# The loop over the tiles written out as a straight program, in a gated-scan and ternary block

## Chip, cores, metric

One core of one Trainium2 chip. The metric is the device time of one execution, in microseconds (us). The engines are TensorE (PE; its weight loads are PEld), VectorE (DVE), ScalarE (ACT), GpSimd (POOL) and SyncE (SP, which only issues DMAs here). Each runs its own instruction stream, and they meet only through semaphores.

## The reference

The input is x (2 sequences of 8192 rows, 512 wide, f32). Two layers follow, each of the form x + layernorm(f(layernorm(x))):

```
# layer 1: a gated linear scan along the sequence
xn    = layernorm(layernorm(x)) * ln_w + ln_b
alpha = sigmoid(xn @ W_alpha.T + b_alpha)
u     = xn @ W_B.T + b_B
h[t]  = alpha[t] * h[t-1] + u[t]
y     = h @ W_C.T + b_C + D * layernorm(x)
x     = x + layernorm(y)
# layer 2: ternary weights, activations rounded to 4 bits
xh    = layernorm(x) @ Hadamard(512)
xq    = round(xh / scale) * scale          # scale = max|xh| of the row / 7
x     = x + layernorm(xq @ ternary(weight).T)
```

## The kernel before

The 16384 rows are cut into 128 tiles of 128 rows. Four tiles of one sequence make a group of 512 rows, for which the projections are done with the state on the partitions: for each block of 128 states, 12 matmuls of 128x512 make UU (the scan's input) and 12 make AL (its gate). DVE runs the scan over the 512 columns of a block (line 384, tile hf), with the last column of the same block's earlier group of that sequence as its start. Twelve more matmuls read the state out into YY for one tile (line 561); 8 of 128x128 make the Hadamard product XH (line 597) from zT, and 4 of 128x512 the ternary product FF (line 573) from qT. zT, qT and the projections' input nT come out of transposing DMAs that SP issues.

The work is a software pipeline by hand. In beat s every engine does, in a fixed order, the step of tile s that is due: statistics of tile s on DVE, its normalisation one beat later, a projection of block s-5, a scan of s-6, a readout of s-9, the residual of s-10, the Hadamard product of s-12, the rounding of s-13, the ternary product of s-14, the output of s-15, its store in s-16. Each step waits for counts of semaphores that the steps before it raise once per tile (wait(), which is line 176), and each engine has its own function beat(k0, s), in which k0 is the tile at which a round of 16 beats begins.

beats() (lines 186 to 194) sets the rounds. Round 0 is written out with k0 = 0, and in it prepare(s) puts the preparation of the weights between the beats. A loop on each engine follows, in which k0 is a register that runs over 16, 32, ... 112: 7 passes of 16 beats, 6 returns to its first instruction. In it each count to wait for and each address in HBM is k0 plus a constant. The 16 beats (17 on SP) that empty the pipeline are written out with k0 = 128. UU, AL, XH and TB are one bank of PSUM each, so PE's projection UU of a block waits for the scan of the block before it, and the reduction over XH (line 368, amx) is the first instruction of DVE's beat.

Of the kernel before, what the change touches and what calls it, by code (L numbers as in the profile page):

```python
# [42 lines left out]
ROUND_BEATS = 16  # L43


def gated_scan_ternary_block(nc, x, Wa, ba, WB, bB, WC, bC, D, lw, lb, FW, ident, signs, out):
# [3 lines left out]
    TILES = B * T // P  # L50
# [7 lines left out]
    with ExitStack() as ctx:  # L58
# [6 lines left out]
        def sem(name):  # L65
            return ctx.enter_context(nc.semaphore(name))
# [77 lines left out]
        def turned(n):  # L144
# [15 lines left out]
         sig_done, uev_done, scan_done, hhi_done, hlo_done, dx_done, Y_done, yev_done, bny_done, aggy_done,  # L160
         ty_done, powy_done, x1_done, shy_done, shifted_done, sqz_done, tz_done, zs_done, bf1_done,
         bf2_done, hi2_done, lo2_done, XH_done, amax_done, step_done, recip_done, q_done, q16_done, F_done,
         fev_done, bnf_done, aggf_done, tf_done, shf_done, shift_done, final_done, q_begun, n_begun, z_begun) = [sem(n) for n in (
            "lw_loaded", "ident_loaded", "row_loaded", "d_loaded", "wc_loaded", "fw_loaded", "memset_done", "prep_v",
            "wl_done", "w_scaled", "w_turned", "w_hi", "w_lo", "wlb_done", "sums_done", "norms_done", "top_done",
            "wc_hi", "bnx_done", "aggx_done", "tx_done", "pows_done", "nbx_done", "er_done", "gr_done",
# [1 line left out]
            "hhi_done", "hlo_done", "dx_done", "Y_done", "yev_done", "bny_done", "aggy_done", "ty_done",  # L168
            "powy_done", "x1_done", "shy_done", "shifted_done", "sqz_done", "tz_done",             "zs_done", "bf1_done", "bf2_done", "hi2_done", "lo2_done", "XH_done", "amax_done", "step_done",
            "recip_done", "q_done", "q16_done", "F_done", "fev_done", "bnf_done", "aggf_done", "tf_done", "shf_done",  # L170
            "shift_done", "final_done", "q_begun", "n_begun", "z_begun")]

        def wait(eng, s, count):

            if not isinstance(count, int) or count > 0:
                eng.wait_ge(s, count)

        def live(k0, tile):

            return not isinstance(k0, int) or 0 <= k0 + tile < TILES  # L180
# [4 lines left out]

        def beats(eng, beat, last=LAST):

            for s in range(ROUND_BEATS):
                beat(0, s)
            with eng.Fori(ROUND_BEATS, TILES - ROUND_BEATS + 1, ROUND_BEATS) as k0:  # L190
                for s in range(ROUND_BEATS):
                    beat(k0, s)
            for s in range(last):
                beat(TILES, s)

        def rows(k0, n):

            half = n // (2 * G)
            return (n // G) % 2, k0 * (P // 2) + half * GT + (n % G) * P
# [9 lines left out]
        def _(dve):  # L209
# [154 lines left out]
            def beat(k0, s):  # L364
# [110 lines left out]
                if first(k0):  # L475
                    prepare(s)

            beats(dve, beat)


        @block.tensor
        def _(pe):
# [82 lines left out]
            def beat(k0, s):  # L565
# [35 lines left out]
                if first(k0):  # L601
                    prepare(s)

            beats(pe, beat)


        @block.scalar
        def _(act):
# [92 lines left out]
            def beat(k0, s):  # L701
# [61 lines left out]
                if first(k0):  # L763
                    prepare(s)

            beats(act, beat)


# [99 lines left out]
        @block.sync  # L868
        def _(sp):
            def load(k0, n):  # L870
                b, t0 = rows(k0, n)

                wait(sp, final_done, k0 + n - XS + 1)
                sp.dma_start(xt[:, n % XS, :], x[b, bass.ds(t0, P), :]).then_inc(x_loaded[n % XS], 16)

            def row(v):
                return v.rearrange("(a d) -> a d", a=1).broadcast_to([P, DM])

            load(0, 0)
            sp.dma_start(lwb, row(lw)).then_inc(lw_loaded, 16)  # L880
            for j in range(2):
                sp.dma_start(Wa_raw[:, j, :], Wa[j * P:(j + 1) * P, :]).then_inc(wa_loaded[j], 16)
            sp.dma_start(I128[:, :], ident[:, :]).then_inc(ident_loaded, 16)
            load(0, 1)
            for j in range(2, C):
                sp.dma_start(Wa_raw[:, j, :], Wa[j * P:(j + 1) * P, :]).then_inc(wa_loaded[j], 16)
            sp.dma_start(Dbc[:, :], row(D)).then_inc(d_loaded, 16)
            sp.dma_start(lbb, row(lb)).then_inc(row_loaded, 16)
            sp.dma_start(ba_c, ba.rearrange("(j p) -> p j", p=P), allow_slow_non_contiguous=True).then_inc(row_loaded, 16)
            sp.dma_start(bB_c, bB.rearrange("(j p) -> p j", p=P), allow_slow_non_contiguous=True).then_inc(row_loaded, 16)  # L890
            load(0, 2)
            for j in range(C):
                sp.dma_start(WB_raw[:, j, :], WB[j * P:(j + 1) * P, :]).then_inc(wb_loaded[j], 16)
            for n in range(3, C + 2):
                load(0, n)
            sp.dma_start(WC_raw[:, :, :], WC.rearrange("(j p) d -> p j d", p=P)).then_inc(wc_loaded, 16)
            sp.dma_start(bCb[:, :], row(bC)).then_inc(wc_loaded, 16)
            sp.dma_start(FW_raw[:, :, :], FW.rearrange("(j p) d -> p j d", p=P)).then_inc(fw_loaded, 16)
            for n in range(C + 2, 2 * C):
                load(0, n)  # L900
            sp.dma_start(S128[:, :], signs[:, :]).then_inc(fw_loaded, 16)

            def beat(k0, s):
                t, z, q, n = s - 1, s - 12, s - 13, s - 16
                b_in, t_in = rows(k0, s)
                if live(k0, s) and not (isinstance(k0, int) and k0 + s < 2 * C):
                    if isinstance(k0, int) and k0 + s == XS - 2 * C:
                        sp.wait_ge(w_turned, C)
                    if isinstance(k0, int) and k0 + s == XS - C:
                        sp.wait_ge(prep_v, ready["WC"])  # L910
                    wait(sp, final_done, k0 + s - XS + 1)
                    sp.dma_start(xt[:, s % XS, :], x[b_in, bass.ds(t_in, P), :]).then_inc(x_loaded[s % XS], 16)
                if live(k0, n):
                    b, t0 = rows(k0, n)
                    wait(sp, final_done, k0 + n + 1)
                    sp.dma_start(out[b, bass.ds(t0, P), :], ob[:, n % OS, :]).then_inc(stored[n % OS], 16)
                if live(k0, z):
                    wait(sp, lo2_done, k0 + z + 1)
                    sp.sem_inc(z_begun, 1)
                    sp.dma_start_transpose(zT[:, z % 2, :, :, :].rearrange("p h c t -> p (h c) t"),  # L920
                                           z16[:, z % 2, :, :].rearrange("p h d -> p (h d)")).then_inc(z_turned[z % 2], 16)
                if live(k0, q):
                    wait(sp, q16_done, k0 + q + 1)
                    sp.sem_inc(q_begun, 1)
                    sp.dma_start_transpose(qT[:, q % 2, :].rearrange("p (c t) -> p c t", c=C),
                                           q16[:, q % 2, :]).then_inc(q_turned[q % 2], 16)
                if live(k0, t):
                    par, i = (t // G) % 2, t % G
                    wait(sp, lo1_done, k0 + t + 1)
                    sp.sem_inc(n_begun, 1)  # L930
                    sp.dma_start_transpose(nT[:, par, :, :, i * P:(i + 1) * P].rearrange("p h c t -> p (h c) t"),
                                           n16[:, t % 2, :, :].rearrange("p h d -> p (h d)")).then_inc(n_turned[t % 2], 16)

            beats(sp, beat, 17)
            for n in range(OS):
                sp.wait_ge(stored[n], 16 * TILES // OS + 16)
# [27 lines left out]
```

## Time and profile before

| | |
|---|---|
| three runs | 1333.31, 1333.36, 1335.47 us, median 1333.36 |
| profiled execution | 1332.98 us, of which its span is 1331.2 |
| busy share of the span | PE 92%, DVE 90%, POOL 79%, ACT 77%; PE's weight loads 44% |
| mean granted clock of PE | 0.971 |
| DMA | 157.39 MB, mean 118 GB/s |

Shares are of the span from the first to the last instruction; the 1.8 us by which the execution is longer lie around it. An engine that waits for a semaphore is idle. Register arithmetic, branches, semaphore instructions and the issue of DMAs don't count as busy.

### The profile page before, as it was taken

Reading aid. Unit: us, or ns where it says so; the run is one execution under the profiler, and the core shown is the slowest. Engines: PE = TensorE matmul, PEld = TensorE weight load, DVE = VectorE, ACT = ScalarE, POOL = GpSimd, SP = SyncE. Lnnn points to the kernel's source line nnn. Section 1 sums busy time; section 2 is a strip of 40 time slices with the busy share of each in tenths; the row PEclk is TensorE's granted clock in tenths of the full one; section 3 lists DMA queues with packets and bytes.
Section 4 is the critical chain, followed back from the end, with each engine's and each line's share of the span. In section 5 each row is a group of like instructions: output and inputs, shape, how many; then the busy total and the mean of one; then the engine's idle time right before and its main releaser. Section 6 shows DMA issues by size and latency. Waiting matters only on the chain.

```text
span 1331.2 us, 24365 instructions
## 1 busy us (share of the span) xinstructions
PE 1220.3 (92%) x6280; PEld 585.3 (44%) x6344; DVE 1193.2 (90%) x3273; ACT 1018.8 (77%) x1715; POOL 1045.0 (79%) x1198
## 2 busy tenths in 40 slices
PE   2259999999999999999999999999999999999963
PEld 2124444444444444444444444444444444444421
DVE  4375899998999999998999989998999989999886
ACT  3435788887888778887888878887888878888663
POOL 5556888887888878887888878887888878888652
PEclk9679999999999999999999999999999999999986
DMA  7012566655556555555555555555555555555333
GB/s 237 19 32 64 100 131 129 126 131 116 134 119 138 119 123 126 131 130 117 126 130 131 119 123 127 136 120 124 121 136 125 127 116 132 133 118 119 76 80 87
DMA packets 381067, 157.39 MB, mean 118 GB/s; under 512 B 345504, under 2 KB 345632, under 8 KB 380960
## 3 DMA queue, kind: packets, MB, share of 16 engines
q1 hardware_dynamic: 380960, 156.41, 51.8%
q14 instruction: 94, 0.77, 0.2%
q8 instruction: 13, 0.21, 0.1%
HBM read 38.90 MB, written 33.55 MB: 54 GB/s over the span
## 4 chain that ended last, share of the span: by engine, by line
PE 82%; DVE 7%; issue 5%; POOL 3%; ACT 2%; DMA 1%; DVEq 0%; POOLq 0%; SPq 0%; ACTq 0%
PE UU L543 24%; PE AL L543 23%; PE YY L561 23%; PE FF L573 7%; PE XH L597 4%; DVE hf L384 1%; PE YY L556 1%; POOL xt L786 1%; POOL hf L792 1%; DMA zT<-z 1%; POOL rs L861 1%; DVE YY L402 1%; ACT al L761 1%; DVE z L393 1%; DVE st_f L436 1%
## 5 line engine op out<-in xcount | busy, mean ns | idle before, releaser
L543 PE MATMUL UU<-nT,WBT 128*128 128x512 f16 x1536 | 360.4, 385 | 49.9 <-DVE hf L384 27.4
L561 PE MATMUL YY<-WCT,hT 128*128 128x512 f16 x1536 | 356.1, 382 | 3.4
L543 PE MATMUL AL<-nT,WaT 128*128 128x512 f16 x1536 | 352.5, 379 | 0.0
L543 PEld LDWEIGHTS UU<-nT,WBT 128*128 128x128 f16 x1536 | 150.5, 99 | 240.1 <-DVE hf L384 35.0
L842 POOL TENSOR_TENSOR dx<-n,Dbc 128x512 f32<-128x512 f32 x128 | 164.6, 1286 | 111.7 <-DVE YY L402 104.2
L543 PEld LDWEIGHTS AL<-nT,WaT 128*128 128x128 f16 x1536 | 150.4, 98 | 181.9 <-issue 1.3
L561 PEld LDWEIGHTS YY<-WCT,hT 128*128 128x128 f16 x1536 | 151.2, 98 | 169.5 <-issue 5.2
L861 POOL TENSOR_TENSOR rs<-ve,pw 128x4 f32<-128x4 f32 x142 | 144.7, 1019 | 58.7 <-DVE ve L466 55.2
L754 ACT ACTIVATE xt<-xt,t_y 128x512 f32<-128x512 f32 x128 | 92.5, 722 | 97.4 <-DVE t_y L458 97.2
L845 POOL TENSOR_TENSOR hT<-hf,hT 128x512 f16<-128x512 f32 x128 | 148.4, 1159 | 19.8 <-ACT hT L720 19.8
L853 POOL TENSOR_TENSOR n<-n 128x512 f16<-128x512 f32 x128 | 147.9, 1156 | 15.4 <-ACT n L745 15.4
L384 DVE TENSOR_TENSOR_SCAN hf<-al,hf,UU 128x512 f32<-128x512 f32 x120 | 152.5, 1271 | 0.0
L573 PE MATMUL FF<-ternT,qT 128*128 128x512 f16 x512 | 133.9, 385 | 7.0 <-DMA qT<-q 7.0
L761 ACT ACTIVATE al<-AL,cols 128x512 f32<-128x512 f32 x128 | 99.0, 774 | 46.3 <-PE AL L543 45.7
L830 POOL TENSOR_TENSOR w<-xt 128x256 f32<-128x256 f32 x128 | 92.9, 726 | 40.2 <-DVE xt L473 40.2
L725 ACT ACTIVATE ob<-xt,t_f 128x512 f32<-128x512 f32 x128 | 92.4, 722 | 36.2 <-DVE t_f L396 35.9
L418 DVE SCALAR_TENSOR_TENSOR FF<-FF,qs,swbc 128x512 f32<-128x512 f32 x128 | 97.1, 758 | 19.3 <-PE FF L573 3.8
L368 DVE TENSOR_REDUCE amx<-XH 128x1 f32<-128x512 f32 x128 | 88.0, 687 | 29.1 <-issue 18.3
L729 ACT ACTIVATE qm<-XH,qi 128x512 f32<-128x512 f32 x128 | 87.9, 687 | 32.4 <-DVE qi L410 31.7
L734 ACT ACTIVATE n<-xt,nb_x,rs 128x512 f32<-128x512 f32 x128 | 102.7, 803 | 12.6 <-DVE nb_x L372 12.6
L750 ACT ACTIVATE UU<-UU,cols 128x512 f32<-128x512 f32 x128 | 95.5, 746 | 13.9 <-PE UU L543 13.8
L707 ACT ACTIVATE TB<-WC_raw,rs 128x512 f32<-128x512 f32 x128 | 87.7, 685 | 20.6 <-issue 13.3
(137 smaller groups left out, 2144.4 us busy)
## 6 DMA issues: line engine op xcount, KB each, us to landing
xt<-in_L_attn_x_dram SPq DMA_DIRECT2D x128, 256.0 KB, 3.0
out_dram<-ob SPq DMA_DIRECT2D x128, 256.0 KB, 3.0
nT<-n SPq DMA_TRANSPOSE x128, 3.1
zT<-z SPq DMA_TRANSPOSE x128, 3.0
qT<-q SPq DMA_TRANSPOSE x128, 2.4
hf<-in_L_attn_W_alpha_w_dram SPq DMA_DIRECT2D x4, 256.0 KB, 4.9
hf<-in_L_attn_W_B_w_dram SPq DMA_DIRECT2D x4, 256.0 KB, 6.9
WC_raw<-in_L_attn_W_C_w_dram SPq DMA_DIRECT2D x1, 1024.0 KB, 8.3
```

The costliest lines, as they stand in the source:

```text
L384: nc.vector.tensor_tensor_scan(hf[:, (t6 // G) % 2, t6 % G, :], al[:, t6 % 2, :], UU[:, :], start, ALU.mult, ALU.add).then_inc(scan_done, 1)
L418: nc.vector.scalar_tensor_tensor(out=FF[t14 % 2][:, :], in0=FF[t14 % 2][:, :], scalar=qs[:, t14 % SS, :], in1=swbc[:, :], op0=ALU.mult, op ...
L543: last = nc.tensor.matmul(bk[:, :], WT[:, wh, c, (a % G) * P:(a % G + 1) * P], nT[:, i_par, nh, c, :], start=p == 0 and c == 0, stop=p == ...
L561: last = nc.tensor.matmul(YY[n % 2][:, :], hT[:, par, hh, c, i * P:(i + 1) * P], WCT[:, wh, c, :], start=False, stop=c == C - 1 and hh == 1)
L573: last = nc.tensor.matmul(FF[t14 % 2][:, :], qT[:, t14 % 2, c * P:(c + 1) * P], ternT[:, c, :], start=c == 0, stop=c == C - 1)
L734: nc.scalar.activation(n1[:, t1 % 2, :], xt[:, t1 % XS, :], ACT.Identity, bias=nb_x[:, t1 % SS, :], scale=rs[:, t1 % SS, 0:1]).then_inc(n1 ...
L750: nc.scalar.activation(UU[:, :], UU[:, :], ACT.Identity, bias=bu[:, t5 % G:t5 % G + 1], scale=su[:, t5 % G:t5 % G + 1]).then_inc(uev_done, 1)
L761: nc.scalar.activation(al[:, t5 % 2, :], AL[:, :], ACT.Sigmoid, bias=bap[:, t5 % G:t5 % G + 1], scale=saA[:, t5 % G:t5 % G + 1]).then_inc( ...
L842: nc.gpsimd.tensor_tensor(dx[:, t2 % DXS, :], n1[:, t2 % 2, :], Dbc[:, :], ALU.mult).then_inc(dx_done, 1)
L845: nc.gpsimd.tensor_tensor(hT[:, (t6 // G) % 2, 1, t6 % G, :], hf[:, (t6 // G) % 2, t6 % G, :], hT[:, (t6 // G) % 2, 0, t6 % G, :], ALU.sub ...
L853: nc.gpsimd.tensor_tensor(n16[:, t1 % 2, 1, :], n1[:, t1 % 2, :], n16[:, t1 % 2, 0, :], ALU.subtract).then_inc(lo1_done, 1)
L861: nc.gpsimd.tensor_tensor(rs[:, s % SS, :], ve[:, s % SS, :], pw[:, 0:4], ALU.pow).then_inc(pows_done, 1)
```

## The change

beats() calls beat(0, s) for all s from 0 to 143 (144 on SP), so k0 is the constant 0 everywhere. The loop, its register, its branch, and the arithmetic on counts and addresses are gone, and each count to wait for is a constant. Three semaphores that SP raised by one before each transposing DMA (z_begun, q_begun, n_begun), for which nothing waits, go too. No tile, order of steps, buffer or other wait is touched.

```
 def beats(eng, beat, last=LAST):
-    for s in range(ROUND_BEATS):
+    for s in range(TILES + last):
         beat(0, s)
-    with eng.Fori(ROUND_BEATS, TILES - ROUND_BEATS + 1, ROUND_BEATS) as k0:
-        for s in range(ROUND_BEATS):
-            beat(k0, s)
-    for s in range(last):
-        beat(TILES, s)
...
                 if live(k0, z):
                     wait(sp, lo2_done, k0 + z + 1)
-                    sp.sem_inc(z_begun, 1)
...
                 if live(k0, q):
                     wait(sp, q16_done, k0 + q + 1)
-                    sp.sem_inc(q_begun, 1)
...
                 if live(k0, t):
                     par, i = (t // G) % 2, t % G
                     wait(sp, lo1_done, k0 + t + 1)
-                    sp.sem_inc(n_begun, 1)
```

On DVE, this is how the loop ends in the program before: the last three steps of a pass, the two instructions that close it, and then the first step of the emptying beats, which a pass that isn't the last doesn't reach; it goes back to the row L368 of the next piece.

```order
L466 TENSOR_SCALAR ve<-mv_f 128x1
L469 SCALAR_TENSOR_TENSOR ob<-FF,rs,ob 128x512
L473 SCALAR_TENSOR_TENSOR xt<-YY,rs_y,xt 128x512
L190 REGISTER_ALU
L190 COMPARE_AND_BRANCH
L368 TENSOR_REDUCE amx<-XH 128x1
```

On DVE, this is how the loop begins before, behind the last step of round 0; the rows L176 compute counts to wait for.

```order
L473 SCALAR_TENSOR_TENSOR xt<-YY,rs_y,xt 128x512
L190 UNCONDITIONAL_BRANCH
L190 ISA
L368 TENSOR_REDUCE amx<-XH 128x1
L372 TENSOR_SCALAR nb_x<-mv_x,rs 128x1
L176 REGISTER_ALU x2
L384 SCALAR_TENSOR_TENSOR hf<-al,hf,UU 128x512
L388 TENSOR_SCALAR qs<-amx 128x1
```

On DVE, this is the change at every such border between beats (the lines are 5 lower there: L363 is the L368 of before, L379 the scan of L384).

```order
L461 TENSOR_SCALAR ve<-mv_f 128x1
L464 SCALAR_TENSOR_TENSOR ob<-FF,rs,ob 128x512
L468 SCALAR_TENSOR_TENSOR xt<-YY,rs_y,xt 128x512
L363 TENSOR_REDUCE amx<-XH 128x1
L367 TENSOR_SCALAR nb_x<-mv_x,rs 128x1
L379 SCALAR_TENSOR_TENSOR hf<-al,hf,UU 128x512
L383 TENSOR_SCALAR qs<-amx 128x1
```

Nothing stands between two beats any more, and no register instruction between the steps; the steps have kept their order. On PE, a pass begins like this before, with the ternary product and the projections of a beat.

```order
L190 UNCONDITIONAL_BRANCH
L190 ISA
L571 ISA
L573 MATMUL FF<-ternT,qT 128x512 x4
L176 REGISTER_ALU
L543 MATMUL UU<-nT,WBT 128x512 x12
L543 MATMUL AL<-nT,WaT 128x512 x12
L176 REGISTER_ALU
```

On PE, the change has the same matmuls in the same order.

```order
L568 MATMUL FF<-ternT,qT 128x512 x4
L538 MATMUL UU<-nT,WBT 128x512 x12
L538 MATMUL AL<-nT,WaT 128x512 x12
L592 MATMUL XH<-S,zT 128x128 x8
L551 MATMUL YY<-bC,ones 128x512
```

The branch and the register rows have gone from it and nothing else has moved; in all, DVE's list grows from 893 rows to 3261, since the steps of the 7 passes now stand there one by one.

## Rows read from the trace of the kernel before

**Rows 1.** The page: span; busy us, share and xinstructions of each engine.

```profile
span 1331.2 us, 24365 instructions
...
PE 1220.3 (92%) x6280; PEld 585.3 (44%) x6344; DVE 1193.2 (90%) x3273; ACT 1018.8 (77%) x1715; POOL 1045.0 (79%) x1198
```

**Rows 2.** Timeline of PE, three projections: start us, us, instruction, xcount.

```profile
140.93 2.75 PE L543 MATMUL UU<-nT,WBT 128*128 128x512 f16 x12
...
159.52 2.75 PE L543 MATMUL UU<-nT,WBT 128*128 128x512 f16 x12
...
308.25 2.75 PE L543 MATMUL UU<-nT,WBT 128*128 128x512 f16 x12
```

**Rows 3.** Timeline of PE around one loop end [idle <-releaser]; the last projection.

```profile
609.24 2.75 PE L543 MATMUL UU<-nT,WBT 128*128 128x512 f16 x12
...
620.24 2.76 PE L543 MATMUL UU<-nT,WBT 128*128 128x512 f16 x12 [1.54 <-DVE hf L384]
...
629.66 2.76 PE L543 MATMUL UU<-nT,WBT 128*128 128x512 f16 x12
...
1257.72 2.75 PE L543 MATMUL UU<-nT,WBT 128*128 128x512 f16 x12
```

**Rows 4.** The chain that ended last there: start us, us, what.

```profile
614.46 3.63 issue
618.09 0.04 DVEq L190
...
618.18 0.11 DVE amx L368
```

**Rows 5.** Waits of DVE over the run: us, times, longest us.

```profile
DVE amx L368 <- issue: 18.3, 6, 3.1
```

**Rows 6.** The loop's own instructions on DVE: ns min/median/max, first and last start.

```profile
L190 DVEq FUSED_REGOPS  x7: 44/44/50, 164.7 to 1069.5; - x7
L190 DVEq ALU_OP  x7: 40/40/40, 313.3 to 1216.3; - x7
L190 DVEq COMPARE_BRANCH  x7: 55/63/63, 313.4 to 1216.4; - x7
```

**Rows 7.** Timeline of DVE around that loop end.

```profile
606.50 1.27 DVE L384 TENSOR_TENSOR_SCAN hf<-al,hf,UU 128x512 f32<-128x512 f32 x1
...
618.18 0.69 DVE L368 TENSOR_REDUCE amx<-XH 128x1 f32<-128x512 f32 x1 [3.12 <-issue]
...
622.98 0.76 DVE L418 SCALAR_TENSOR_TENSOR FF<-FF,qs,swbc 128x512 f32<-128x512 f32 x1 [0.47 <-DVE st_y L413]
...
627.61 0.68 DVE L368 TENSOR_REDUCE amx<-XH 128x1 f32<-128x512 f32 x1
...
636.66 0.68 DVE L368 TENSOR_REDUCE amx<-XH 128x1 f32<-128x512 f32 x1
```

**Rows 8.** Windows: busy us of PE, PEld, DVE, ACT, POOL; clock, DMA, GB/s.

```profile
165.00:313.40 148.40, 147.98 (x774) 71.04 (x780) 143.60 (x401) 123.74 (x208) 125.34 (x145) 1.00 0.61 129
1216.00:1267.00 51.00, 50.84 (x270) 24.49 (x271) 44.71 (x109) 38.06 (x65) 35.48 (x44) 1.00 0.36 81
```

**Rows 9.** The page, instruction queues: packets, MB, share of the engines' span.

```profile
q14 instruction: 94, 0.77, 0.2%
q8 instruction: 13, 0.21, 0.1%
```

**Rows 10.** Waits' register arithmetic on DVE; SP's extra increment: ns, as above.

```profile
L176 DVEq ALU_OP  x203: 40/40/52, 165.4 to 1203.9; - x102
...
L919 SPq EVENT_SEMAPHORE  x128: 17/17/17, 132.6 to 1312.0; - x128
```

**Rows 11.** Timeline of PE after the last projection: state readouts.

```profile
1270.00 2.75 PE L561 MATMUL YY<-WCT,hT 128*128 128x512 f16 x12
...
1277.72 4.44 PE L561 MATMUL YY<-WCT,hT 128*128 128x512 f16 x12
...
1294.13 4.78 PE L561 MATMUL YY<-WCT,hT 128*128 128x512 f16 x12
```

More of the change, by code:

```diff
@@ L162, in gated_scan_ternary_block @@
          bf2_done, hi2_done, lo2_done, XH_done, amax_done, step_done, recip_done, q_done, q16_done, F_done,
-         fev_done, bnf_done, aggf_done, tf_done, shf_done, shift_done, final_done, q_begun, n_begun, z_begun) = [sem(n) for n in (
+         fev_done, bnf_done, aggf_done, tf_done, shf_done, shift_done, final_done) = [sem(n) for n in (
             "lw_loaded", "ident_loaded", "row_loaded", "d_loaded", "wc_loaded", "fw_loaded", "memset_done", "prep_v",
@@ L170, in gated_scan_ternary_block @@
             "recip_done", "q_done", "q16_done", "F_done", "fev_done", "bnf_done", "aggf_done", "tf_done", "shf_done",
-            "shift_done", "final_done", "q_begun", "n_begun", "z_begun")]
+            "shift_done", "final_done")]
         def wait(eng, s, count):
@@ L186, in beats @@
         def beats(eng, beat, last=LAST):
-            for s in range(ROUND_BEATS):
+            for s in range(TILES + last):
                 beat(0, s)
[L190 to L194, printed above, removed]
         def rows(k0, n):
@@ L918, in beat @@
                     wait(sp, lo2_done, k0 + z + 1)
-                    sp.sem_inc(z_begun, 1)
                     sp.dma_start_transpose(zT[:, z % 2, :, :, :].rearrange("p h c t -> p (h c) t"),
@@ L923, in beat @@
                     wait(sp, q16_done, k0 + q + 1)
-                    sp.sem_inc(q_begun, 1)
                     sp.dma_start_transpose(qT[:, q % 2, :].rearrange("p (c t) -> p c t", c=C),
@@ L929, in beat @@
                     wait(sp, lo1_done, k0 + t + 1)
-                    sp.sem_inc(n_begun, 1)
                     sp.dma_start_transpose(nT[:, par, :, :, i * P:(i + 1) * P].rearrange("p h c t -> p (h c) t"),
```

## The prediction

> **What bounds the kernel now.** I read the page first: PE is busy for 92% of the span and DVE for 90% [rows 1], so either could set the pace, and an average can't tell which. The timeline of PE tells. The projection of tile 8 starts at 140.93 us, that of tile 10 at 159.52 and that of tile 26 at 308.25 [rows 2]. Between the last two lie 16 beats of (308.25 - 159.52) / 16 = 9.296 us. [...] So a beat is 9.30 us of matmuls back to back; that is PE's floor, and no change of other engines lowers it.
>
> Next I asked where PE falls behind this floor. From tile 8 to the last tile, whose projection starts at 1257.72 [rows 3], there are 119 beats: 1257.72 - 140.93 = 1116.79 us. At the floor they would take 119 x 9.2956 = 1106.18. So PE loses 10.61 us in this stretch, which is most of the program. The waits of DVE show the pattern: the reduction that opens DVE's beat (amx) sat idle before it 6 times, for 18.3 us in all and never over 3.1, and what it waited for is given as "issue", which is nothing that the profile shows [rows 5]. The loop goes back 6 times.
>
> One of the six, read closely: after DVE's branch the chain that ended last stands still for 3.63 us until the first instruction of the loop's body, the register step of line 190, at 618.09, and amx starts at 618.18 [rows 4]. DVE alone lost 3.12 us of work time there [rows 7]. How much of that reaches PE follows from the scan: in an undisturbed beat DVE's scan starts at 606.50 and takes 1.27, so it is over at 607.77 [rows 7], and PE wants it for its projection at 609.24 [rows 3]: 1.47 us of slack. What is left, 3.12 - 1.47 = 1.65, is about the 1.54 us for which PE waits for the scan at 620.24. In starts of projections: 620.24 - 609.24 = 11.00 and 629.66 - 620.24 = 9.42 instead of 9.30, so 1.70 + 0.12 = 1.82 us are lost here [rows 3]. The mean over the six is 10.61 / 6 = 1.77. DVE then works its delay off, at (636.66 - 627.61) = 9.05 us a beat against PE's 9.30 [rows 7], and is back in step long before the pass ends.
>
> **The change part by part.** *The returns.* Six taken branches go, and with each the standstill behind it. As the rows have it, the sum of their cost to PE is 10.61 us, and this is what I take. Bounds: no more, since PE then has its floor in every beat; no less than nothing as long as straight code brings no stalls of its own.
>
> [...]
>
> *Straight code in place of the passes.* What costs nothing in a loop that is resident may cost something in a program that is read once: every instruction must now be brought in. The page has 94 packets with 0.77 MB and 13 with 0.21 MB on the instruction queues [rows 9], 0.98 MB of 157.39 MB in all. Were all of it repeated seven times, 5.9 MB more would move, under 4% of the traffic, on engines that are 0.61 busy in the first pass [rows 8]. For stalls there are two witnesses. The first pass and the round before it run code that no engine has run before, and in them PE keeps its 9.296 us with 0.42 us idle in 148.40; the last projections, also written out, have 50.84 busy us in 51.00 [rows 8]. The row nearest to a stall is the 0.47 us before FF in the second beat of a pass [rows 7]; it is under the 1.47 us of slack, and if all of it came through it is already in the 1.77 of a return. I take nothing, with an upper bound of 0.47 for each stretch of 16 beats, 7 x 0.47 = 3.3 us.
>
> *Register arithmetic.* The counts cost DVE 203 instructions of 0.040 us, 8.1 us over 112 beats [rows 10], or 0.07 us a beat. PE's pace covers them: DVE could do a beat in 9.05 and is given 9.30. Without this cover, with DVE as the bound, up to 8.1 us would come on top. PE's own have the same cover: the beats of round 0 (140.93 to 159.52, 9.295 each) wait on constants and are no faster than the first pass, which waits on registers [rows 2]. So nothing.
>
> *The three increments on SP.* Each takes 17 ns, 128 times [rows 10], ahead of a transposing DMA. In the steady beats PE never waits for these DMAs; in the tail, where PE does wait for them, I estimate that the chain goes through 5: 5 x 0.017 = 0.09 us, which I take. No wait is added anywhere, so nothing new is queued behind a waiting instruction. What is late next once the returns are gone is nothing but PE itself.
>
> *The tail.* It is the same code as before, but PE's clock in it is not steady: two of the readouts on the chain take 4.44 and 4.78 us where one at the full level takes 2.75 [rows 11], since PE stood idle ahead of them. [...] If neither were, 1.69 + 2.03 = 3.7 us would go; if a third were caught like the first, and these two wholly (about 5.3, twice a readout's matmuls, an estimate: 0.9 and 0.5 more), 3.1 would come. I take no difference.
>
> **The sum.** The profiled execution took 1332.98 us, 1.8 more than its span of 1331.2, and 0.4 less than the median of the runs. 1332.98 - 10.61 - 0.09 = 1322.3 us, 0.8% faster.
>
> **The rivals.**
> 1. *Some stalls stay.* Straight code makes DVE or ACT late now and then by more than the slack. For it: the 0.47 us before FF comes in the first pass too, at a place where nothing is returned to. Against it: PE's row of starts shows no trace of that. With one to five stalls of a return's price left, 1.8 to 8.8 us come back: 1324.1 to 1331.1; three make it 1327.6.
> 2. *Only the branch goes.* The standstill of 3.63 us is named by nothing, so it might be a periodic halt that falls on the border for another reason, or one that moves elsewhere. Then only the loop's own instructions are saved, 0.063 + 0.040 + 0.044 us [rows 6], six times 0.147 = 0.9: 1332.1, no change that can be told. [...] Against it: it comes exactly between the branch of line 190 and the first instruction behind it, at every return.
> 3. *Slower: each new piece of code is waited for.* If the standstill is the price of code that isn't there, and straight code is always new, each of the packets on the instruction queue could cost one. DVE executes 3273 of the 6186 instructions of DVE, ACT and POOL [rows 1], so an estimated 50 of 94 packets are its own; 50 x 1.77 = 88 us more, 1322.3 + 88 = 1411. It decides as soon as more than six such stalls come in the whole run. Against it: in the first pass there is none, in a code that is as new as that of the change.
> 4. *The tail falls out of my bounds*: below 1318.5, with more of it at the full clock.
>
> **How the numbers follow.** The forecast with the tail's bounds, 1318.6 to 1325.4, has a chance of 0.80; rival 1 has 0.08, rival 2 0.04, rival 3 0.04, rival 4 0.04. The range is the forecast's, opened a little to 1318.5 and 1326.0 for one left stall or the 0.4 us by which the median lay above the profiled execution; it holds 0.8 and a small part of rival 1. A measurement of this kernel tells a difference from none at about 0.2%, 2.7 us: faster means under 1330.7. Faster: the forecast, rival 4 and nearly all of rival 1, 0.92. Same: rival 2, 0.04. Slower: rival 3, 0.04.
>
> **What would show it.** In the profile of the change, starts of projections 9.30 us apart from tile 8 to tile 127, 1106 us in all instead of 1116.8; no wait of DVE for "issue" at amx; no wait of PE for the scan after tile 8; more packets on the instruction queues with the same busy share of the DMA engines. DVE's busy time stays at 1193 us, in a shorter span. The prediction is wrong if DVE, ACT or SP show waits for "issue" of over 1.5 us at other lines, if PE's beats are longer than 9.30 in the steady part, or if the time after the last projection differs from the 73.5 us of before (1331.2 - 1257.72) by more than 3.

## The result, and the profile after

The change took 1322.68 us (median of 4 runs, 1320.81 to 1324.03) against 1333.67 us for the kernel before beside it (4 runs): a ratio of 0.9921, with a 95% interval of 0.9908 to 0.9934. Forecast were 1322.3 us.

The page of the changed kernel's profiled execution (1322.95 us) gives the span, the busy time of the engines, and what the instruction queues moved.

```profile
span 1320.6 us, 22594 instructions
...
PE 1222.9 (93%) x6344; PEld 586.7 (44%) x6344; DVE 1199.3 (91%) x3273; ACT 1020.3 (77%) x1715; POOL 1044.5 (79%) x1198
...
q8 instruction: 50, 0.82, 0.3%
q14 instruction: 75, 0.61, 0.2%
```

The span is 10.6 us shorter than before [rows 1], and the engines have done the same work in it: the 64 matmul records by which the trace of before falls short (6280 where the weight loads have 6344) are missing from that trace and not from its work. The instruction queues moved 1.43 MB in place of 0.98: q8 50 packets for 13, but q14 75 for 94 [rows 9].

PE's timeline shows the projections of tile 8, of the two tiles between which the third return lay before, and of the last tile.

```profile
140.93 2.75 PE L538 MATMUL UU<-nT,WBT 128*128 128x512 f16 x12
...
605.72 2.75 PE L538 MATMUL UU<-nT,WBT 128*128 128x512 f16 x12
...
615.01 2.75 PE L538 MATMUL UU<-nT,WBT 128*128 128x512 f16 x12
...
1247.13 2.75 PE L538 MATMUL UU<-nT,WBT 128*128 128x512 f16 x12
```

615.01 - 605.72 = 9.29 us stand where 11.00 stood [rows 3], and from tile 8 to the last 1247.13 - 140.93 = 1106.20 us in place of 1116.79. The window over what were passes 2 to 7 says the same in one row: PE is busy for all of its 902.60 us, at a granted clock of 1.00.

```profile
313.40:1216.00 902.60, 902.60 (x4764) 433.10 (x4763) 873.41 (x2423) 751.63 (x1262) 762.99 (x876) 1.00 0.60 128
```

In the waits of DVE, one row with "issue" as what was waited for is left; the 18.3 us ahead of amx [rows 5] are gone.

```profile
DVE gr L440 <- issue: 0.4, 1, 0.4
```

In the tail, the same two readouts are caught by the lower clock: the granted clock was 0.50 from 1268 to 1271 us and from 1281.5 to 1288, and 1.00 from 1271.2 to 1281. From the last projection to the end it is 1320.6 - 1247.13 = 73.47 us, where it was 73.48.

```profile
1267.06 4.44 PE L556 MATMUL YY<-WCT,hT 128*128 128x512 f16 x12
...
1283.42 5.11 PE L556 MATMUL YY<-WCT,hT 128*128 128x512 f16 x12
```

### The profile page after: what moved, and what is told of

It is laid out like the page before. It is cut to its first block, busy times and chain, and to the rows that moved or that the text cites. A ratio compares the mean times of both kernels' runs of the same rounds, so it can differ in the third digit from the quotient of the medians.

```text
span 1320.6 us, 22594 instructions
## 1 busy us (share of the span) xinstructions
PE 1222.9 (93%) x6344; PEld 586.7 (44%) x6344; DVE 1199.3 (91%) x3273; ACT 1020.3 (77%) x1715; POOL 1044.5 (79%) x1198
## 4 chain that ended last, share of the span: by engine, by line
PE 89%; DVE 3%; POOL 3%; issue 2%; DMA 1%; ACT 1%; POOLq 0%; SPq 0%; DVEq 0%; ACTq 0%
PE YY L556 25%; PE UU L538 25%; PE AL L538 25%; PE FF L568 8%; PE XH L592 4%; PE YY L551 2%; POOL xt L781 1%; POOL hf L787 1%; DMA zT<-z 1%; POOL rs L856 1%; DVE hf L379 0%; DMA hf<-in_L_attn_W_alpha_w_dram 0%; ACT n L729 0%; POOL n L848 0%; POOL dx L837 0%
## 5 line engine op out<-in xcount | busy, mean ns | idle before, releaser
L379 DVE TENSOR_TENSOR_SCAN hf<-al,hf,UU 128x512 f32<-128x512 f32 x120 | 152.6, 1271 | 0.0
L397 DVE SCALAR_TENSOR_TENSOR YY<-YY,gr,dx 128x512 f32<-128x512 f32 x128 | 97.1, 759 | 4.9 <-PE YY L556 4.3
L832 POOL TENSOR_TENSOR WC_raw<-w 128x256 f32<-128x256 f32 x128 | 92.8, 725 | 10.0
```

What stands on the lines that cost most here:

```text
L379: nc.vector.tensor_tensor_scan(hf[:, (t6 // G) % 2, t6 % G, :], al[:, t6 % 2, :], UU[:, :], start, ALU.mult, ALU.add).then_inc(scan_done, 1)
L397: nc.vector.scalar_tensor_tensor(out=YY[t10 % 2][:, :], in0=YY[t10 % 2][:, :], scalar=gr[:, t10 % SS, :], in1=dx[:, t10 % DXS, :], op0=ALU ...
```

## The experiments

Each was timed over three rounds in turn with the kernel before on the same chip, where that took 1332.5 us: 1332.45 on the chip of one pass, three returns, the branch announced and the body of 32 beats, 1332.56 on that of the other four. The change itself wasn't run there, so the runs compare with 1332.5 and, by the change's ratio, with 1332.5 x 0.9921 = 1322.0. Each starts from the kernel before, with the lines shown changed, and does all of the computation. "Late" is counted from the 9.30 us between two projections.

**One pass.** The loop, its register, its arithmetic and SP's increments stay, but nothing returns.

```
-            with eng.Fori(ROUND_BEATS, TILES - ROUND_BEATS + 1, ROUND_BEATS) as k0:
-                for s in range(ROUND_BEATS):
+            with eng.Fori(ROUND_BEATS, ROUND_BEATS + 2, TILES) as k0:
+                for s in range(TILES - ROUND_BEATS):
...
-            return (n // G) % 2, k0 * (P // 2) + half * GT + (n % G) * P
+            t0 = k0 * (P // 2) + half * GT + (n % G) * P
+            if not isinstance(k0, int):
+                t0 = nc.s_assert_within(t0, 0, T - P, skip_runtime_bounds_check_because="k0 is 16")
+            return (n // G) % 2, t0
```

The second piece only states the bounds of an address.

> The loop stays, with its register, the arithmetic on counts and addresses and SP's three increments, but its body is 112 beats long and runs once, so nothing returns. Theory (the returns cost 10.6 us, the rest nothing): 1322.5 to 1323.5 us, no wait of DVE for 'issue' at amx, starts of projections 9.30 us apart throughout. Rival (waits on constants and the removed increments are part of the gain): between 1324 and 1333 us, with beats longer than 9.30 us.

Measured: 1322.70 us, ratio 0.9921 [0.9905, 0.9938]. In its profile, DVE's waits have no row for amx and "issue"; the short ones are below, with the register arithmetic that DVE still does (line 176).

```profile
DVE FF L421 <- DVE st_y L416: 0.9, 2, 0.5
...
DVE gr L448 <- issue: 0.4, 1, 0.4
...
L176 DVEq ALU_OP  x125: 40/40/52, 165.6 to 1193.5; - x125
```

From tile 8 to the last tile it is 1247.35 - 141.15 = 1106.20 us here too, so all of the gain comes with the returns. This program has 125 of the 203 register instructions of before on DVE, and all of the increments; that the rest of the arithmetic costs PE nothing either is seen further down, where the announced branch keeps all 203.

**Three returns.** 64 beats written out, then four passes.

```
-            for s in range(ROUND_BEATS):
+            for s in range(4 * ROUND_BEATS):
                 beat(0, s)
-            with eng.Fori(ROUND_BEATS, TILES - ROUND_BEATS + 1, ROUND_BEATS) as k0:
+            with eng.Fori(4 * ROUND_BEATS, TILES - ROUND_BEATS + 1, ROUND_BEATS) as k0:
```

> 64 beats written out, then 4 passes of 16 beats: 3 returns in place of 6. Theory (a price per return): 1322.7 + 3 x 1.77 = 1328.0 us, 3 waits of DVE for 'issue' of about 3.1 us. Rival (a cost of having a loop at all, paid once): 1333 us; rival (written-out code only pays when nothing loops after it): no change from 1333.

Measured: 1328.04 us, ratio 0.9967 [0.9953, 0.9981]: half the returns, about half the cost, as forecast. DVE's waits have the three standstills.

```profile
DVE amx L368 <- issue: 9.0, 3, 3.1
```

One thing was not forecast. PE now waits at its own returns too: its waits, its branch (line 190 on the weight loads' queue) and its instruction queue say so.

```profile
PE FF L573 <- issue: 3.5, 3, 1.4
...
L190 PEldq COMPARE_BRANCH  x4: 76/3922/4293, 760.3 to 1211.6; - x4
...
q8 instruction: 59, 0.97, 0.3%
```

In the kernel before, the same branch on the same body took a fifth of a microsecond.

```profile
L190 PEldq COMPARE_BRANCH  x7: 76/208/236, 313.7 to 1216.7; - x7
```

q8 goes with PE's code and not with DVE's: below it has 13 packets where DVE alone is written out and 50 where the other engines are, and here three of its packets start between 760 and 771 us, around PE's branch at 760.3. Before, no packet of q8 starts from 307 to 1229 us, so PE had its whole body at hand there, and here, where the body lies further back in the program, it had not: 59 packets against 13 [rows 9]. It added little. The projections from tile 8 to the last take 1111.36 us, 5.16 above the floor or 1.72 a return. But only at the third return does PE wait for the scan (0.30 us); at the first two its own waits of 1.42 and 1.21 us ahead of FF are what makes it late. That 1328.0 was met is thus in part luck: DVE's standstill, less the slack, and PE's own happen to be of one size.

**The branch announced.** The loop of before with all six returns, and at the top of each pass an instruction on each engine that names the branch at its end (BRANCH_PREFETCH_HINT in the trace, 7 times on DVE).

```
-            with eng.Fori(ROUND_BEATS, TILES - ROUND_BEATS + 1, ROUND_BEATS) as k0:
+            with nc.Fori(ROUND_BEATS, TILES - ROUND_BEATS + 1, ROUND_BEATS, engines=[eng.engine],
+                         hint_back_edge=True) as k0:
```

> [...] Theory (the standstill behind the branch is code that isn't there yet): the wait at amx shrinks from 3.1 us to under 1.5 us, which PE doesn't feel, and the time is 1322.5 to 1325 us. Rival (the standstill belongs to the taken branch or to leaving the loop's register state): 1333 us and 3.1 us at amx as before.

Measured: 1322.00 us, ratio 0.9917 [0.9900, 0.9933]. DVE's timeline shows amx on both sides of the third return; the page's rows for the instruction queues follow.

```profile
602.49 0.69 DVE L369 TENSOR_REDUCE amx<-XH 128x1 f32<-128x512 f32 x1
...
612.19 0.69 DVE L369 TENSOR_REDUCE amx<-XH 128x1 f32<-128x512 f32 x1
...
q14 instruction: 59, 0.48, 0.1%
q8 instruction: 13, 0.21, 0.1%
```

The two instructions stand 612.19 - 602.49 = 9.70 us apart, where before they stood 618.18 - 605.77 = 12.41 us apart, and behind the branch nothing of the standstill of 3.1 us is left: amx starts 0.04 us after the step ahead of it has ended (xt, at 611.40 for 0.75 us), and at the other five returns 0.08 us after it at most. What DVE is idle for in this beat, 0.47 us ahead of st_f at 609.16, comes before the branch and is well inside the slack. From tile 8 to the last tile it is 1247.37 - 141.17 = 1106.20 us, with all six returns, all 203 register instructions of DVE and all increments in place. So the return itself was never dear. What the standstill was is seen in the packets of the instruction queues. In the trace of before its 3.63 us [rows 4] hold three packets of q14, the 12 us from 600 to 612 none on either queue, and at each of the six returns three packets start between DVE's branch and amx (614.40 to 618.18 us at the third). With the branch announced, none starts between DVE's branch and its scan (611.48 to 612.92 us at the third), at any of the six. So DVE waited for code that was asked for only behind the branch, and with the announcement the code was at hand when the branch came. How it came to be there isn't shown: q14 has 59 packets here against 94 [rows 9], and packets don't name their engine.

**DVE written out, the others looped**, and the reverse. The first kernel takes the straight path on DVE alone:

```
+            if eng.engine == mybir.EngineType.DVE:
+                for s in range(TILES + last):
+                    beat(0, s)
+                return
             for s in range(ROUND_BEATS):
                 beat(0, s)
```

> DVE's program is written out, the four other engines keep the loop and its 6 returns. Theory (each engine stands still by itself at its own return, and only what is left after the slack reaches PE): ACT's standstill of 2.8 us makes DVE's step z late by about 2.4, which less PE's slack of 1.47 costs 0.9 us a return: 1322.5 + 6 x 0.9 = 1328 us, and DVE shows no wait for 'issue'. Rival (DVE's standstill was the only one that counts): 1322.5 us. Rival (the returns of the other engines cost as much as DVE's): 1333 us.

Measured: 1326.75 us, ratio 0.9954 [0.9937, 0.9970]. The chain that was forecast stands in the timelines of ACT, DVE and PE, at the third return.

```profile
615.88 0.69 ACT L711 ACTIVATE TB<-WC_raw,rs 128x512 f32<-128x512 f32 x1 [2.58 <-issue]
...
617.25 0.69 DVE L397 TENSOR_TENSOR z<-TB,z 128x512 f16<-128x512 f32 x1 [2.23 <-ACT z L716]
...
616.44 2.75 PE L547 MATMUL UU<-nT,WBT 128*128 128x512 f16 x12
...
626.48 2.76 PE L547 MATMUL UU<-nT,WBT 128*128 128x512 f16 x12 [0.58 <-DVE hf L388]
```

ACT comes back 2.58 us late, DVE's z waits 2.23 for it, and PE's projection behind it starts 626.48 - 616.44 = 10.04 us after the one before, 0.74 late (0.9 was forecast); over the six returns it is 0.62 to 0.79. The second has != in place of ==, so that DVE alone loops.

> Only DVE keeps the loop and its 6 returns, the four others are written out. Theory (DVE's standstill of 3.1 us sets the price of a return, the others' lie beside it): 6 waits for 'issue' at amx, 1322.5 + 6 x 1.77 = 1333 us. Rival (the engines' standstills add up): 1326 to 1330 us.

Measured: 1332.57 us, ratio 1.0005 [0.9996, 1.0015]: the whole cost of before, from DVE's returns alone, with the six waits in its profile. (The profiled execution is the fastest of ten, 1331.18 us; its projections lose 9.12 us where those of before lose 10.61.)

```profile
DVE amx L372 <- issue: 16.8, 6, 3.3
```

So here the standstills of the engines, 3.1 us on DVE and 2.6 on ACT, lie beside each other, and the longest in PE's way counts: all engines looped take 1332.56 us, DVE alone 1332.57.

**A body of 32 beats**, two returns.

```
-            for s in range(ROUND_BEATS):
+            for s in range(2 * ROUND_BEATS):
                 beat(0, s)
-            with eng.Fori(ROUND_BEATS, TILES - ROUND_BEATS + 1, ROUND_BEATS) as k0:
-                for s in range(ROUND_BEATS):
+            with eng.Fori(2 * ROUND_BEATS, TILES - 2 * ROUND_BEATS + 1, 2 * ROUND_BEATS) as k0:
+                for s in range(2 * ROUND_BEATS):
                     beat(k0, s)
```

> 32 beats written out, then 3 passes of 32 beats: 2 returns, and a body twice as long on every engine. Theory (DVE's standstill sets the price, PE's own return is free): 1322.7 + 2 x 1.77 = 1326.2 us. Rival (PE's return was free only because PE kept the whole shorter body, and the longer one has to be brought in again): PE waits by itself at a return, some 3 to 4 us each, 1329 to 1331 us, with PE idle ahead of FF at the return.

Measured: 1337.89 us, ratio 1.0037 [1.0024, 1.0050]. A third of the returns, and slower than with all six: both expectations missed. The timelines of DVE and PE at the first return, and PE's branch, tell why.

```profile
616.33 0.69 DVE L368 TENSOR_REDUCE amx<-XH 128x1 f32<-128x512 f32 x1 [4.31 <-issue]
...
619.52 1.28 DVE L384 TENSOR_TENSOR_SCAN hf<-al,hf,UU 128x512 f32<-128x512 f32 x1 [2.38 <-issue]
...
606.20 2.75 PE L543 MATMUL UU<-nT,WBT 128*128 128x512 f16 x12
...
615.90 1.03 PE L573 MATMUL FF<-ternT,qT 128*128 128x512 f16 x4 [1.11 <-issue]
620.86 4.25 PE L543 MATMUL UU<-nT,WBT 128*128 128x512 f16 x12 [3.92 <-DVE hf L384]
...
631.65 2.75 PE L543 MATMUL UU<-nT,WBT 128*128 128x512 f16 x12
...
L190 PEldq COMPARE_BRANCH  x3: 79/3985/4187, 611.7 to 1221.9; - x3
```

PE does wait by itself, 1.11 us ahead of FF, but the rival overrated that: its branch of 3.99 us begins at 611.7, and the matmuls issued ahead of it run until 614.79. The larger part is DVE: it stands still twice, 4.31 us ahead of amx and again 2.38 us ahead of the scan, only one step later. PE's projection starts 620.86 - 606.20 = 14.66 us after the one before, 5.36 late, and after the idle time part of it runs at the lower clock (granted 0.64 from 621 to 625 us): 4.25 us in place of 2.75, so that the next starts 10.79 us on, another 1.49 late. The second return loses 5.76 and 2.71, so the two lose 15.3 us, and 1322.0 + 15.3 = 1337.3 is within a microsecond of the time measured.

**The long body, announced.** As above, with hint_back_edge=True.

> The body of 32 beats with its 2 returns, each branch announced at the top of its pass. Theory (all of what the long body lost, on DVE twice at each return and on PE, is code that isn't there yet): 1322 to 1324 us, with no wait for 'issue' over 1.5 us on DVE or PE. Rival (a long body has a price of its own beside the return): above 1326 us.

Measured: 1323.19 us, ratio 0.9930 [0.9913, 0.9946]. The time is as forecast; that no wait for "issue" of over 1.5 us would be left is not. One of DVE is, not at a return but 29 us after the loop was left, ahead of t_y at 1234.33 us; it makes PE 0.49 us late, and what it waited for wasn't tried.

```profile
DVE t_y L459 <- issue: 2.9, 1, 2.9
```

At the first return amx starts at 611.28 us and the scan at 612.01, 0.75 and 1.48 us after DVE's branch at 610.53, with one packet of q14 between branch and scan; unannounced the scan came 8.17 us after the branch (611.35 to 619.52 us), with eight packets of q14 and two of q8 between. So what the long body lost at its returns was code not yet there, and beside that these runs show no price of a long body but the 0.49 us. PE's branch is not free even so: its median is 1.20 us, against 3.99 unannounced and 0.22 in the announced short body.

**The long body, with DVE's loop moved in the program** (head_slot=0). Code comes in pieces: q14 moved 0.77 MB in 94 packets [rows 9], 8.2 KB each. Where in such a piece the loop's head lay, and that it now begins one, no trace shows; it is my own estimate of the layout. The lines are shown against the body of 32 beats.

```
+            heads = {eng.engine: 0} if eng.engine == mybir.EngineType.DVE else None
-            with eng.Fori(2 * ROUND_BEATS, TILES - 2 * ROUND_BEATS + 1, 2 * ROUND_BEATS) as k0:
+            with nc.Fori(2 * ROUND_BEATS, TILES - 2 * ROUND_BEATS + 1, 2 * ROUND_BEATS, engines=[eng.engine],
+                         head_slot=heads) as k0:
```

> The body of 32 beats with its 2 returns, but DVE's loop is moved so that its first instruction begins a block of code. Theory (the second standstill on DVE, 2.4 us ahead of the scan and a few instructions behind the first, comes because the loop's head lies close before the end of a block): the wait of hf for 'issue' is gone, the one of amx stays at 3 to 4.5, a return costs PE 1.7 to 3, and the time is 1326 to 1329 us. Rival (the second standstill comes from the long body itself, wherever it lies): 1337 us with both waits.

Measured: 1332.23 us over ten runs, 1328.69 to 1336.74, ratio 0.9992 [0.9983, 1.0002]. The wait of hf is gone (it starts at 618.56 us, 0.73 after amx, where it was 3.19), as the theory had it, but the time is above its range and amx waits longer than it allowed. The profiled execution is the slowest of the ten (1336.74 us); DVE's row at the first return, PE's rows and the window show what is lost there.

```profile
617.83 0.69 DVE L370 TENSOR_REDUCE amx<-XH 128x1 f32<-128x512 f32 x1 [4.79 <-issue]
...
607.23 2.75 PE L545 MATMUL UU<-nT,WBT 128*128 128x512 f16 x12
...
617.23 1.04 PE L575 MATMUL FF<-ternT,qT 128*128 128x512 f16 x4 [1.41 <-issue]
619.89 5.30 PE L545 MATMUL UU<-nT,WBT 128*128 128x512 f16 x12 [1.62 <-DVE hf L386]
624.98 3.12 PE L545 MATMUL AL<-nT,WaT 128*128 128x512 f16 x12
...
632.05 2.75 PE L545 MATMUL UU<-nT,WBT 128*128 128x512 f16 x12
...
620.00:625.00 5.00, 5.00 (x13) 1.69 (x13) 4.80 (x14) 3.64 (x6) 3.60 (x4) 0.50 0.48 125
```

PE was idle for 1.41 us ahead of FF and 1.62 ahead of the projection, and then its clock was at the lower level, 0.50: 5.30 + 3.12 us for what takes 2.75 + 2.75, so 2.9 us lost to the clock. Starts are 12.66 and 12.16 us apart where 9.30 are due, 6.2 lost at a return, and the same at the second. A third standstill is new: at 313.3 us, where DVE first enters the moved loop, its trace has a branch that the unmoved long body has not, and amx waits 2.98 us for "issue" behind it, which makes PE 1.56 late. Moving the loop thus took one standstill from each return and put one at the entry. Without the clock's 2.9 at both returns this execution would have taken an estimated 1330.9 us. The runs of this kernel scatter by 8 us; that the clock falls in some executions and not in others would do much of it, but only one was profiled, and the mean granted clock doesn't settle it (0.962 in the slowest run, but 0.977 in the next and 0.971 in the fastest), so that stays open.

## Why the prediction was right

*The floor and the loss.* It said that PE would do 119 beats in 1106.18 us; they took 1106.20, with PE busy for all of 902.60 us of them at a granted clock of 1.00, so a beat of 9.30 us is matmuls back to back. The 10.61 us were the returns, all of them: with the loop kept and only the returns taken away (one pass), or only announced, the time is that of the change.

*The price of a return.* 3.12 us of DVE less 1.47 of slack, with a little in the next beat, 1.77 a return. That it is DVE's price is shown by the run in which DVE alone loops, which has the whole cost; the 1328.04 of half the returns, where 1328.0 was worked out, owes something to luck, as PE's own waits stood in for DVE's there. The prediction spoke of DVE only; that ACT has a standstill of its own that would cost about 0.7 a return, hidden behind DVE's, came out of the run with DVE written out.

*What costs nothing.* Register arithmetic and constants: shown by the pass of 112 beats and by the announced branch, both with 1106.20 us from tile 8 to the last. Of the 0.09 us taken for the increments in the tail no run shows anything: the tail without them is 0.01 shorter. Straight code: rival 3 is false, since PE is never idle in 902.60 us, and rival 1 too, as the three short waits of DVE that remain (0.4 to 0.5 us each, for nothing that another engine does) stay inside the slack. The 0.42 us idle that the prediction read in the first pass were not there: the same window of the changed kernel has 148.40 busy us with 782 matmul records, where before 774 were kept. Rival 2, a halt that isn't tied to the jump, falls with the announced branch. The bound of 5.9 MB of new code was far too wide: 0.45 MB more were moved, because the returns had fetched code again too: before, 12 packets of q14 start in each of the passes 2 to 7. I had expected more packets on both queues; q14 has fewer. And DVE's busy time, taken as unchanged at 1193 us, is 1199.3 for the same 3273 instructions; it lies under PE's pace and costs nothing.

*The tail.* Taken as unchanged, it was, to 0.01 us in the profiled executions. The lower clock caught the same two readouts, so neither of the bounds was touched: 3.7 us less if both had run at the full level (1.69 + 2.03), 3.1 more if a third had not. That PE stood idle ahead of them holds: before, it was idle for 3.44 us ahead of the beat with the readout at 1277.72 and for 4.04 us ahead of that at 1294.13, while those at 1270.00 and 1285.24, with 2.17 and 1.56 us idle ahead, took 2.75 us. In the change it was idle for 3.04 and 3.98 us ahead of the two caught, and for 2.10 and 1.57 ahead of those at 1259.35 and 1274.59, which took 2.75.

*What a return is made of.* The branch instruction takes 63 ns on DVE [rows 6], and the wait behind it 50 times that: 3.1 us on DVE and 2.6 on ACT, and 0.08 at most on DVE when the branch is announced.

## What to carry to other kernels

A loop's cost is read at its border: look for an engine that waits for nothing the profile shows, right behind its branch, take off the slack of the engine that sets the pace, and multiply by the returns: here 1.77 us by 6, 10.6 in all. Writing the loop out and announcing the branch gave the same time here (0.9921 and 0.9917 of before), so a program too long to write out can be kept as a loop. Fewer returns with a longer body are not a safe middle way: two returns cost more than six here (1337.89 us against 1332.45), where PE no longer had the body at hand and DVE stood still twice at each.

## What I had not expected of the hardware

In these runs what a return costs PE by itself depends on where the loop lies. The same body of 16 beats kept PE's code at hand in one program (13 packets on q8, branch 0.21 us) and not in another (59 packets, 3.92 us); why, wasn't tried. And DVE paid 3.1 us once at a return of the short body, 4.3 and 2.4 us one step apart at one of the long, and 4.8 once with the loop's first instruction moved, so in these runs the place of that instruction decided on the second; why the first grows with the body wasn't tried. In the run with the loop moved, PE's granted clock fell to 0.50 (620 to 625 us) after two idle stretches of 1.41 and 1.62 us with 1.04 us of matmuls between them, but not after the single 1.54 us of a return before [rows 3].
